# A routed-expert layer on one core: the combine weights spread over the loop, another place for the extra blocks, and another way to load and sum the results

### What is the reference?

```python
x = x + layernorm(attn(layernorm(x)))      # x: [2, 512, 256], a gated linear recurrence
x = x + layernorm(ffn(layernorm(x)))

def ffn(hidden_states, ...):               # E, I, K = (64, 176, 6)
    x = hidden_states.reshape(-1, 256)     # 1024 tokens
    probs = softmax(x @ gate_w.T)
    topk_w, topk_idx = top_k(probs, K)
    topk_w = topk_w / sum(topk_w, axis=-1, keepdims=True)
    combine = sum(one_hot(topk_idx, E) * topk_w[..., None], axis=1)
    h = silu(einsum('th,eih->tei', x, experts_w1))
    y = einsum('tei,ehi->teh', h, experts_w2)
    routed_out = einsum('teh,te->th', y, combine)
    g, u = split(x @ shared_gate_up.T, 2, axis=-1)
    return routed_out + (silu(g) * u) @ shared_down.T
```

### Which lines change?

The combine weights are worked out by 22 DVE operations; these now run one for each loop step, in steps 4 to 25, instead of all in step 4. The two extra blocks run as steps 56 and 57, ahead of the last eight experts, and their rows and weights are loaded from the point where step 50 begins in the queue of loads. The six planes of `y_rows` are no longer loaded chunk by chunk after all scatters. The planes of choices 5, 4 and 3 are each loaded whole (1 MB) as soon as the scatter that can last write to them has landed (steps 60, 61 and 62), and DVE adds them, weighed, to `work`. The planes of choices 2, 1 and 0 are loaded chunk by chunk after the last scatter, and PE sums them: each is multiplied by a diagonal matrix of its weights (24 of them, made by ScalarE in steps 32 to 55) and accumulated in PSUM. DVE then adds that sum to `work`, takes the statistics and the normalisation by pairs of chunks, ScalarE scales all chunks, and DVE adds all residuals.

```diff
         def sb(name, shape, dt=F32):
@@ -84,8 +85,10 @@
         rows0 = sb("rows0", [P, TB * TOPK * W])
         rows1 = sb("rows1", [P, TB * TOPK * W])
         xrow = [r[:].rearrange("p (j k w) -> p j k w", j=TB, k=TOPK) for r in (rows0, rows1)]
-        yk = [r[:, TOPK * C * j:TOPK * C * (j + 1)].rearrange("p (k d) -> p k d", k=TOPK)
-              for r in (rows0, rows1) for j in range(TB)]
+        LOW = TOPK // 2
+        ya = {k: rows0[:, NT * C * n:NT * C * (n + 1)].rearrange("p (c d) -> p c d", c=NT)
+              for n, k in enumerate(range(LOW, TOPK))}
+        yb = [rows1[:, LOW * C * c:LOW * C * (c + 1)].rearrange("p (k d) -> p k d", k=LOW) for c in range(NT)]
 
         def scan_part(n, k):
         r4_flat = r4[:].rearrange("p c d -> p (c d)")
@@ -147,6 +151,7 @@
         x_b, h_b, y_b = (bank[5], bank[7]), bank[0:2], bank[2:4]
         x2T_b = ((bank[0], bank[1]), (bank[6], bank[7]))
         dn_b = (bank[6], bank[4], bank[6], bank[4])
+        sum_b = (bank[4], bank[6], bank[5], bank[7])
 
         x_in = [sem(f"x_in{k}") for k in range(4)]
 
@@ -234,6 +242,14 @@
         def scattered(s):
 
             return 16 * (s // 8 + 1)
+
+        def is_extra(s):
+
+            return X0 <= s < X0 + EXTRA
+
+        def expert(s):
+
+            return s if s < X0 else s - EXTRA
 
         UP = (1, 2, 4, 8)
         assert T % (2 * UP[-1]) == 0
@@ -299,29 +315,43 @@
+            def load_extra():
+
+                sp.wait_ge(ext_fill, 16 * EXTRA)
+                for n in range(EXTRA):
+                    r = sp.value_load(ext_i[0:1, EXTRA + n:EXTRA + n + 1], min_val=0, max_val=E * SPAN + (EXTRA - 1) * P)
+                    sp.dma_start(xz[:, n, :], x_slots[bass.ds(r, P), :]).then_inc(xz_in[n], 16)
+                q = E // 2 % RING
+                sp.wait_ge(y_ps, E - 2 * RING + 2)
+                for n in range(EXTRA):
+                    e = sp.value_load(ext_i[0:1, n:n + 1], min_val=0, max_val=E - 1)
+                    one = w12[bass.ds(e, 1)].rearrange("e p n -> p (e n)")
+                    by_k = one[:, 0:KC * I].rearrange("p (k i) -> p k i", k=KC)
+                    to_k = w_sb[:, q, 0:PW2].rearrange("p (k i) -> p k i", k=KC)
+                    sp.dma_start(to_k[:, :, P * n:P * n + P], by_k[:, :, 0:P]).then_inc(w_ext[n], 16)
+                    sp.dma_start(to_k[:, :, 2 * P + HALF * n:2 * P + HALF * n + IR], by_k[:, :, P:I]).then_inc(w_ext[n], 16)
+                    sp.dma_start(w_sb[:, q, PW2 + C * n:PW2 + C * n + C], one[:, KC * I:KC * I + C]).then_inc(w_ext[n], 16)
+                    sp.dma_start(w_sb[HALF * n:HALF * n + IR, q, PW2 + 2 * C:PW],
+                                 w2b[bass.ds(e, 1)].rearrange("e p n -> p (e n)")).then_inc(w_ext[n], 16)
+
             for s in range(E - 8):
+                if s == E - 2 * RING + 2:
+                    load_extra()
                 if s % 2 and s // 2 + RING < E // 2:
                     sp.wait_ge(y_ps, s + 1)
                     load_pair(s // 2 + RING)
                 sp.wait_ge(scat[s % 8], scattered(s))
                 load_rows(s + 8)
 
...
+            for s in range(NB - TOPK - 7, NB - TOPK):
+                sp.wait_ge(scat[s % 8], scattered(s))
+            for k in range(TOPK)[::-1]:
+                s = NB - 1 - k
+                sp.wait_ge(scat[s % 8], scattered(s))
+                if k >= LOW:
+                    sp.dma_start(ya[k], yr[:, k]).then_inc(ya_in[k], 16)
+            for c in range(NT):
+                sp.dma_start(yb[c], yr[:, 0:LOW, c, :]).then_inc(yb_in[c // 2], 16)
 
             with sp.If(sp.value_load(ext_i[0:1, 2 * EXTRA:2 * EXTRA + 1], min_val=0, max_val=1)):
...
-            for s in range(NB - 8, NB):
-                sp.wait_ge(scat[s % 8], scattered(s))
-            for c in range(NT):
-                sp.dma_start(yk[c], yr[:, :, c, :]).then_inc(yk_in[c], 16)
-
             outv = out.rearrange("(c p) d -> p c d", p=P)
             for k in range(4):
-                if k < 2:
-                    sp.wait_ge(fin_pool, k + 1)
-                else:
-                    sp.wait_ge(fin_dve, k - 1)
+                sp.wait_ge(fin_dve, k + 1)
                 sp.dma_start(outv[:, 2 * k:2 * k + 2, :], work[:, 2 * k:2 * k + 2, :]).then_inc(out_done, 16)
             sp.wait_ge(out_done, 64)
 
...
-                src = xg[:, s % 8, C:C + 1] if s < E else xz[:, s - E, C:C + 1]
+                src = xz[:, s - X0, C:C + 1] if is_extra(s) else xg[:, expert(s) % 8, C:C + 1]
                 pool.indirect_dma_start(y_rows, bass.IndirectOffsetOnAxis(ap=src.bitcast(U32), axis=0),
                                         yS[:, s % 8, :], None).then_inc(scat[s % 8], 16)
 
-            for k in range(2):
-                cs = slice(2 * k, 2 * k + 2)
...
@@ -589,6 +606,10 @@
                     act.wait_ge(consts, 17)
                 act.activation(hT[:, u, :], h_b[u][:, 0:P], ACT.Silu).then_inc(h_done, 1)
                 act.activation(hT_r[r:r + IR, u, :], h_b[u][r:r + IR, P:2 * P], ACT.Silu).then_inc(h_done, 1)
+                if E // 2 <= s < E // 2 + LOW * NT:
+                    c, k = divmod(s - E // 2, LOW)
+                    act.wait_ge(wk_done, 1)
+                    act.activation(diag[:, c, k, :], ident[:], ACT.Copy, scale=wk[:, c, k:k + 1]).then_inc(diag_done, 1)
 
             act.wait_ge(ext_done, 1)
...
-            for h in range(2):
-                first_rsqrt(6 + h, TB * h)
-                normalise(6 + h, in_work, work, TB * h, first=2 * h)
+            for p in range(4):
+                first_rsqrt(6 + p, 2 * p, 2)
+                normalise(6 + p, in_work, work, 2 * p, first=0, n=2)
 
         @block.tensor
@@ -768,7 +789,7 @@
 
             def weights(s):
 
-                q = s // 2 % RING
+                q = (E if is_extra(s) else expert(s)) // 2 % RING
                 return w_sb[:, q, :]
 
...
             def turn_rows(s):
 
-                src = xg[:, s % 8, :] if s < E else xz[:, s - E, :]
+                src = xz[:, s - X0, :] if is_extra(s) else xg[:, expert(s) % 8, :]
                 for k in range(KC):
                     mm = pe.transpose(x_b[s % 2][:, P * k:P * k + P], src[:, P * k:P * k + P], ident[:])
                 mm.then_inc(tx_ps, 1)
@@ -800,19 +821,19 @@
...
+            pe.wait_ge(diag_done, LOW * NT)
+            pe.wait_ge(xT_done, NB)
+            for p in range(4):
+                pe.wait_ge(yb_in[p], 32)
+                for c in (2 * p, 2 * p + 1):
+                    for k in range(LOW):
+                        mm = pe.matmul(sum_b[p][:, C * (c % 2):C * (c % 2) + C], diag[:, c, k, :], yb[c][:, k, :],
+                                       start=(k == 0), stop=(k == LOW - 1))
+                mm.then_inc(sum_ps, 1)
+
...
-            def weigh():
+            def weigh(n):
 
                 every = [P, NT, E]
-                link(dve.tensor_tensor(cw, prob, mask[:], ALU.mult))
-                link(dve.tensor_reduce(wsum[:], cw, AX.X, ALU.add))
-                link(dve.reciprocal(wnorm[:], wsum[:]))
-                link(dve.tensor_tensor(cw, cw, wnorm[:].unsqueeze(2).to_broadcast(every), ALU.mult))
-                for k in range(TOPK):
+                k = (n - 4) // 3
+                if n == 0:
+                    dve.wait_ge(lg_exp, 1)
+                    link(dve.tensor_tensor(cw, prob, mask[:], ALU.mult))
+                elif n == 1:
+                    link(dve.tensor_reduce(wsum[:], cw, AX.X, ALU.add))
+                elif n == 2:
+                    link(dve.reciprocal(wnorm[:], wsum[:]))
+                elif n == 3:
+                    link(dve.tensor_tensor(cw, cw, wnorm[:].unsqueeze(2).to_broadcast(every), ALU.mult))
+                elif n % 3 == 1:
                     link(dve.tensor_tensor(prob, key[:], topk[:, :, k:k + 1].to_broadcast(every), ALU.is_equal))
+                elif n % 3 == 2:
                     link(dve.tensor_tensor(prob, prob, cw, ALU.mult))
+                elif k < TOPK - 1:
                     link(dve.tensor_reduce(wk[:, :, k], prob, AX.X, ALU.add))
+                else:
+                    dve.tensor_reduce(wk[:, :, k], prob, AX.X, ALU.add).then_inc(wk_done, 1)
 
@@ -1113,11 +1154,10 @@
             for s in range(NB + 1):
                 if s < NB:
                     take_rows(s)
+                if 4 <= s < 8 + 3 * TOPK:
+                    weigh(s - 4)
                 if s >= 2:
                     take_output(s - 2)
-                if s == 4:
-                    dve.wait_ge(lg_exp, 1)
-                    weigh()
             take_output(NB - 1)
 
+            def final_add(p):
+
+                cs = slice(2 * p, 2 * p + 2)
+                dve.wait_ge(norm_act, 14 + 2 * p)
+                dve.tensor_tensor(work[:, cs, :], work[:, cs, :], x_sb[:, cs, :], ALU.add).then_inc(fin_dve, 1)
+
             dve.wait_ge(dn_cp, 4)
-            for c in range(NT):
-                dve.wait_ge(yk_in[c], 16)
-                for k in range(TOPK):
```

(78 more changed lines are left out.)

### What did one profiled run look like?

The page is one execution under the profiler, slowest core; times in us unless marked ns, Lnnn a source line. Parts: engine busy times, 40 slices in busy tenths (PEclk is TensorE's granted clock), DMA queues, the critical chain, the costliest instruction groups (busy, mean ns, idle before and its releaser), DMA issues.

```text
span 343.5 us, 4181 instructions
## 1 busy us (share of the span) xinstructions
PE 233.9 (68%) x1264; PEld 185.7 (54%) x1264; DVE 185.0 (54%) x510; ACT 99.3 (29%) x226; POOL 157.0 (46%) x207
## 2 busy tenths in 40 slices
PE   6749707488769992751799899897999999500000
PEld 6325606346255571540698788786987799400000
DVE  5268995878936810169443333333433343239996
ACT  3574460279164123110122122121222222200101
POOL 5027499024777777760266344353444445400020
PEclk9989956959956997786699999999999999955555
DMA  7999999910232334355168989879879747289311
GB/s 248 338 341 339 358 386 393 425 72 3 79 110 94 110 126 136 127 163 212 46 192 288 336 305 314 302 279 327 310 271 309 245 138 191 80 267 349 117 61 62
DMA packets 45462, 76.04 MB, mean 221 GB/s; under 512 B 4672, under 2 KB 36992, under 8 KB 45440
## 3 DMA queue, kind: packets, MB, share of 16 engines
q1 hardware_dynamic: 39872, 60.35, 53.5%
q0 software_dynamic: 5568, 15.42, 12.1%
HBM read 44.08 MB, written 31.67 MB: 220 GB/s over the span
## 4 chain that ended last, share of the span: by engine, by line
PE 33%; DVE 21%; DMA 19%; issue 13%; POOL 9%; ACT 3%; SPq 0%; DVEq 0%; POOLq 0%; ACTq 0%
DMA early<-x_slots 9%; POOL x_slots L450 9%; DVE work L1154 7%; DMA y_rows<-zbuf,early 6%; PE bank L778 5%; PE bank L781 5%; PE bank L789 5%; PE bank L788 5%; PE bank L620 5%; DVE stats L863 4%; PE bank L796 3%; PE bank L628 3%; PE bank L637 2%; DVE mv L866 1%; DMA rows<-y_rows 1%
## 5 line engine op out<-in xcount | busy, mean ns | idle before, releaser
L472 POOL DMA_INDIRECT y_rows<-zbuf,early x64 | 61.8, 966 | 83.6 <-DVE zbuf L1111 81.8
L1111 DVE COPY zbuf<-bank 128x256 f32<-128x256 f32 x66 | 28.0, 425 | 84.7 <-PE bank L789 84.7
L450 POOL DMA_INDIRECT x_slots<-rows,slot_i x48 | 48.1, 1001 | 18.6 <-issue 14.0
L590 ACT ACTIVATE hT<-bank 128x128 f32<-128x128 f32 x66 | 18.3, 278 | 131.3 <-PE bank L781 131.3
L778 PE MATMUL bank<-xT,w_sb 128*128 128x128 f32 x264 | 41.9, 283 | 9.4 <-issue 9.4
L778 PEld LDWEIGHTS bank<-xT,w_sb 128*128 128x128 f32 x264 | 36.3, 199 | 10.0 <-issue 10.0
L781 PE MATMUL bank<-xT,w_sb 128*112 128x128 f32 x264 | 41.2, 281 | 0.0
L1104 DVE COPY xT<-bank 128x256 f32<-128x256 f32 x66 | 27.5, 417 | 25.0 <-PE bank L796 24.9
L788 PE MATMUL bank<-w_sb,hT 128*128 128x256 f32 x132 | 40.9, 392 | 0.0
L789 PE MATMUL bank<-w_sb,hT_r 112*128 112x256 f32 x132 | 40.8, 391 | 0.0
L796 PE MATMUL bank<-ident,early 128*128 128x128 f32 x128 | 26.4, 288 | 19.7 <-DMA early<-x_slots 19.6
(11 more groups left out here) (169 smaller groups left out, 332.6 us busy)
## 6 DMA issues: line engine op xcount, KB each, us to landing
w_sb<-pairs SPq DMA_DIRECT2D x32, 752.0 KB, 6.4
x_slots<-hidT SPq DMA_DIRECT2D x8, 1056.0 KB, 13.2
early<-x_slots SPq DMA_DIRECT2D x64, 132.0 KB, 3.5
y_rows<-zeros SPq DMA_DIRECT2D x6, 1024.0 KB, 11.0
rows<-y_rows SPq DMA_DIRECT2D x8, 768.0 KB, 10.0
x_sb<-x SPq DMA_DIRECT2D x4, 256.0 KB, 3.7
y_rows<-zbuf,early POOLq DMA_INDIRECT x64, 4.6
out<-work SPq DMA_DIRECT2D x4, 256.0 KB, 2.2
```

The source lines that it names most:

```text
L450: pool.indirect_dma_start(x_slots, bass.IndirectOffsetOnAxis(ap=slot_i[:, c, k:k + 1], axis=0), xrow[b][:, j, k, :], None).then_inc(sent[k ...
L472: pool.indirect_dma_start(y_rows, bass.IndirectOffsetOnAxis(ap=src.bitcast(U32), axis=0), yS[:, s % 8, :], None).then_inc(scat[s % 8], 16)
L1111: dve.tensor_copy(yS[:, s % 8, :], y_b[s % 2][:, 0:C]).then_inc(y_done, 1)
```

### How long did it take before?

| what | value |
|---|---|
| median of 3 runs | 348.64 us (346.78 to 348.67) |
| the profiled execution, its own time | 345.45 us |
| the profiled execution, its span | 343.5 us |
| mean granted TensorE clock | 0.842 |
| PE busy | 233.9 us (68%) |
| DVE busy | 185.0 us (54%) |
| GpSimd (POOL) busy | 157.0 us (46%) |
| PE busy in 240 to 255 us | 14.85 us, clock 1.00, DMA share 0.81 |
| PE busy in 150 to 165 us | 3.95 us, clock 0.71, DMA share 0.58 |
| DVE busy in 310 to 320 us | 9.33 us, PE none, DMA share 1.09 |
| last DVE operation | ends at 340.82 us |

### What was predicted before the run?

It saw two stretches that matter: a loop stall with PE waiting on DVE, and a tail set by DVE. Savings of 9 + 9 = 18 us against 348.64 gave about 331 us, 8 in 10 between 325 and 337.

### Faster or slower?

Run time went down by 4.9%.

The changed kernel takes 331.48 us (median of 10 runs, 326.83 to 333.37) against 347.71 us (10 runs) for the kernel before: a ratio of 0.9506, 95% interval 0.9448 to 0.9564. Some executions of a kernel fall into a slower state, and all ratios here leave them out, so they differ a little from the ratios of the medians, which have them in. The profiled execution has a span of 330.0 us, 13.5 us under the 343.5 of before. The medians are 16.2 us apart: the profiled execution of before (345.45 us) was faster than its median.

A forecast was written before the change was run, and what follows sets the result against it.

The forecast's parts named there:

- The stall, forecast at 8 to 9 us: Near 156 us, PE gets nothing for 9.18 us while DVE works through 22 weight operations; spreading them takes 8 to 9 us off.
- The part that was to come back as waits on busy DMA engines: In the loop, DMA engines at 0.8 to 0.9 may give back a little of the gain as waits for weights and rows.
- The extra blocks' new place costs and gives nothing by itself: In the loop, moving the two extra blocks was put at no gain or loss; it only makes the early loads safe.
- The tail, forecast at 9 us: From the last scatter to the end, 42.4 us set by DVE; the end moves from 343.5 to near 334, 9 us earlier.
- Its first half: In the tail, early plane loads hold up the last scatters by perhaps 2 us; PE's first sum is ready near 313 us.
- The mis-sized term: In the tail after the first sum, 4 us of DVE per pair, 16 us, then 5 us for last scaling, add and store.
- The strongest way to the other side: Stall's 9 us return as DMA waits; PE's 24 tail matmuls at half clock (20 us): about 349 us; no separate chance given.

### Why the total was right and its parts were not

The forecast was 331 us and the kernel takes 331.5. It was put together from 9 us in the loop and 9 in the tail; the traces show 2.7 and 12.9. Two errors went opposite ways, so that the total came out within 1 us was luck; the runs separate them.

**The main cause.** The kernel is faster by the sum of two gains, less one loss. Spreading the 22 weight operations over the loop takes away a stall of 9.18 us in which PE had nothing to do: alone on the kernel before it gave 10.7 us (ratio 0.9668), and with the operations in one go again the changed kernel took 10.6 us more. The new loads and sum of the results shorten the time from the last scatter's issue to the end from 45.0 to 32.1 us. The new place of the two extra blocks takes back most of the first gain: alone on the kernel before it cost 9.2 us by the ratio (1.0264, interval 1.0177 to 1.035), 7.0 by the medians. The loop's stretches add up roughly in the same way: 146.45 us before, 10.3 less with the spread alone, 8.5 more with the new place alone, which makes 144.7; 143.8 was measured. These are single executions, and the loop's first 4 us ran at a clock of 0.6 or at 1.00 from one to the next, an estimated 1.6 us that none of the edits acts on, so the agreement is no closer than that.

**The stall, forecast at 8 to 9 us: right, a little small.** One operation of 0.69 us did fit into the 1.22 us that DVE stands idle in each step. The part that was to come back as waits on busy DMA engines was nearly nil: waits for rows went from 9.2 to 9.8 us in total with the spread alone. The clock added to the gain: before, PE ran at a granted clock of 0.50 for 4.2 us behind the stall, and without the stall at full clock, an estimated 2.1 us. (PE was busy 126.24 us instead of 129.80; the rest of that difference lies ahead of the stall.)

**"The extra blocks' new place costs and gives nothing by itself": this is the step that failed.** It was taken from the amount of work, which is the same; what counts is when the loads can be issued. Before, the extra blocks were last, and their loads, ten instructions in one queue, took 8 us in a part of the loop that needed nothing else from that queue: PE's wait for them was 0.2 us. Now step 56 needs them 7 steps after the scatter that the queue waits for. The last goes out at 272.48 us and PE starts at 274.78, after a wait of 4.3 us, and runs the next 2.9 us at a clock of 0.50. With these loads two steps earlier in the queue the wait is 1.2 us and the kernel takes 326.7 us. A loop bound by its traffic would not have gained from that. It is not the order of the blocks by itself that costs, but what the order needs from the queue.

**The tail, forecast at 9 us: 12.9.** Its first half was right: the last scatter held up, the first sum at 313 us (313.1 measured). The hold-up was 3.8 us where 2 were forecast: the scatter lands in 6.17 us beside the plane loads and in 2.40 us with those loads put behind it. The mis-sized term came after the first sum: 4 us of DVE for each pair of chunks, 16 in all, where each pair took 3.0 to 3.1 us, so 12.4 to the end of the fourth; the rest took 4.4 us, not 5. PE was not the limit behind its first sum. That one took 4.5 us (twelve matmul records, two for each of six matmuls) at a mean clock of 0.63; the later ones ran at 1.00, so all 48 records fit in 12.2 us and DVE waited for PE only once, 4.0 us.

For the scatter, the Trainium skill's page "DMA: Bandwidth & Descriptors" (section "Anatomy of one DMA") gives 2.0 us of fixed cost plus bytes over 436 GB/s for a DMA issued from GpSimd. By that, 128 KB make an estimated 2.3 us; the trace agrees with 2.40 us where no other load runs beside it, and has 6.17 where one does.

**What each half of the tail's change gave.** With the three planes loaded only after the last scatter the kernel took 336.9 us and its tail 39.05 us: the early loads are worth 6.9 us of the tail, with the 3.8 that they cost the scatter already taken off. With the whole sum on DVE it took 334.7 us and its tail was 36.2 us: PE's half is worth 4.1 us in the trace and 2.7 in the timed runs, whose intervals overlap. These two leave about 2 us of the 12.9. The trace of the kernel before shows a cost of that size which the prediction did not name. Two of its 48 weighed adds took 1.38 us each and not 0.50, while GpSimd ran two of the residual adds (start us, us, what; from the chain and the timeline):

```profile
325.82 0.50 DVE work L1154
326.35 1.38 DVE work L1154
327.75 1.38 DVE work L1154
329.15 0.50 DVE work L1154
```

```profile
326.14 2.69 POOL L478 TENSOR_TENSOR work<-work,x_sb 128x512 f32<-128x512 f32 x2 [26.67 <-ACT work L493]
```

That is 1.8 us. The two slow adds stand beside GpSimd's adds in both other kernels that keep the old tail, too (1.38 us each, the spread alone and the new place alone). The changed kernel has no GpSimd adds in its tail, and no add there took that long. No run changed this alone, so it is the likely part of the rest, not a shown one. The weighed adds that follow each other without a wait (0.41 us from start to start, 0.52 before) may have a share in it as well; no run isolated that either.

**The strongest way to the other side did not come.** It had the stall's time come back as waits on the DMA engines and PE at half clock for all its matmuls in the tail. The DMA share in the loop rose only from 0.74 to 0.78, and the clock in the tail was back at 1.00 after the first pair.

What stays open: the kernel with the loads two steps earlier still has a loop 2.4 us longer than the one with the spread alone (138.5 against 136.15 us). The wait of 1.2 us is in it, and 1.1 us are busy time of PE for the same 870 matmuls (127.35 against 126.24), at a clock of 0.99 against 1.00. Where in the loop that clock was lost was not followed up.

### What carries over to other kernels?

When work is put into another order, look at the queue that issues its loads, not only at its amount: count what stands ahead of those loads (here the wait for one scatter), how long they take to issue (8 us for ten), and when the first of them is needed. Work that stops the busiest engine for a few microseconds costs the stop and the half-clock work behind it, so it is best fed in single operations into the idle time that each loop step has. Results whose last writer is known early can be loaded beside the loop's end, at the price of slower scatters there.

### What did the runs show of the hardware?

- The same weighed add on DVE (128x256 float32) starts every 0.52 us where each waits for the one before, and every 0.41 us where eight independent ones follow without a wait: 24 of them took 9.84 us in one row of the timeline. The Trainium skill's page "VectorE: DVE Perf Modes" (section "The DRAIN you can't avoid") says of tensor_copy that a semaphore after each operation costs nothing over one after the last. No run here repeats that comparison: every add signals a semaphore in both forms, and what cost 0.11 us each was that the next one waited for it.
- Two of these adds took 1.38 us each while GpSimd added two tiles of 128x512 float32 (2.69 us), in each of three traces; beside no such add they took 0.50.
- A scatter of 128 KB landed in 2.40 us with no load beside it and in 6.17 us with plane loads of 1 MB each in flight.
- After its idle time in the tail PE ran its first twelve recorded matmuls in 4.47 us, at a mean clock of 0.63, and the other 36 in 7.8 us (12.23 less 4.47), at 1.00. So only the first sum was late by the clock.
